# A fused attention stage: maximum transposed a slot later, its parts on another engine, inputs turned ahead of values, rows loaded nine slots ahead

### What is the reference?

```python
# x, ctx: (128, 128, 256); 16 heads of 16; mask: (128, 1, 1, 128)
q = split_heads(layernorm(x) @ Wq.T + bq)
k = split_heads(ctx @ Wk.T + bk)
v = split_heads(ctx @ Wv.T + bv)
scores = einsum('bhqd,bhkd->bhqk', q, k) / sqrt(16)
scores = where(mask == 0, -1e9, scores)
attn = softmax(scores, axis=-1)
x = x + tanh(g_xattn[0]) * (merge_heads(attn @ v) @ Wo.T + bo)
# then layernorm(x) and its 8 routing logits for the experts
```

### What does the change do?

It does four things. The maximum of batch s is transposed at the head of slot s, not at the end of slot s-1, and into `pvbank` in place of `fbank`; the weighing of batch s-1, which writes `pvbank`, waits for the copy `nm`. The two parts of the maximum are made by GpSimd and not by VectorE. TensorE turns the inputs ahead of projecting the values, and ScalarE copies them in that order. The rows of x are loaded nine slots ahead, on four semaphores of their own, without the wait that the context's load keeps; and VectorE's statistics of the new and of the finished batch are interleaved.

```diff
--- before.py
+++ after.py
@@ -155,18 +155,18 @@
     return mm
 
 
-AHEAD_LOAD, AHEAD_STATS, AHEAD_TURN, AHEAD_V = 8, 7, 6, 2
+AHEAD_ROW, AHEAD_LOAD, AHEAD_STATS, AHEAD_TURN, AHEAD_V = 9, 8, 7, 6, 2
 
 
 def slots(eng, n):
 
 
-    for s in range(-AHEAD_LOAD, 4):
+    for s in range(-AHEAD_ROW, 4):
         yield s, s % 4, s // 4
-    with eng.Fori(1, n // 4 - 2) as j:
+    with eng.Fori(1, n // 4 - 3) as j:
         for r in range(4):
             yield 4 * j + r, r, j
-    for s in range(n - 8, n + 2):
+    for s in range(n - 12, n + 2):
         yield s, s % 4, s // 4
 
 
@@ -185,6 +185,7 @@
         self.pair = 2 * j + k // 2
         self.buf = (k // 2) % 2
         self.quad = j + k // 4
+        self.turn = k % 4
 
 
 def cross_attention(nc, ctx, K):
@@ -357,7 +358,8 @@
     mv1, mv2, ve1, ve2 = sb("mv1", [P, 2]), sb("mv2", [P, 2]), sb("ve1", [P, 1]), sb("ve2", [P, 1])
     rs1, sh1, rs2, sh2 = sb("rs1", [P, 1]), sb("sh1", [P, 1]), sb("rs2", [P, 1]), sb("sh2", [P, 1])
 
-    ld = [sem("ld0"), sem("ld1")]
+    rowl = [sem(f"row{i}") for i in range(4)]
+    ctxl = [sem("ctx0"), sem("ctx1")]
     stl = [sem("stack0"), sem("stack1")]
     negd = [sem("neg0"), sem("neg1")]
     zeroed = sem("zeroed")
@@ -438,12 +440,14 @@
                     sp.dma_start(qst[base:base + 2, at.buf, :, at.half * P:(at.half + 1) * P],
                                   nm[tt * H:(tt + 1) * H, :]).then_inc(negd[at.half], 16)
 
+            def load_row(at):
+                sp.dma_start(row(at.b), K.x[bass.ds(at.b, 1)].rearrange("a p d -> p (a d)")).then_inc(rowl[at.turn], 16)
+
             def load(at):
                 if not first(at.b, 2):
                     sp.wait_ge(tin, at.b - 1)
-                sp.dma_start(row(at.b), K.x[bass.ds(at.b, 1)].rearrange("a p d -> p (a d)")).then_inc(ld[at.half], 16)
                 sp.dma_start(cin[:, at.half, :], K.ctx[bass.ds(at.b, 1)].rearrange("a p d -> p (a d)")
-                             ).then_inc(ld[at.half], 16)
+                             ).then_inc(ctxl[at.half], 16)
                 zr = E * K.cap // n
                 sp.dma_start(K.parts[bass.ds(at.b * zr, zr), :].rearrange("r d -> (r d)").rearrange("(p k) -> p k", p=P),
                              zeros[:, :]).then_inc(zeroed, 16)
@@ -455,6 +459,8 @@
                 if r % 2 == 0 and inside(s + 2, n):
                     read_masks(Batch(r, j, 2))
                     read_stacks(s, Batch(r, j, 2))
+                if inside(s + AHEAD_ROW, n):
+                    load_row(Batch(r, j, AHEAD_ROW))
                 if inside(s + AHEAD_LOAD, n):
                     load(Batch(r, j, AHEAD_LOAD))
                 if inside(s + 1, n):
@@ -491,11 +497,23 @@
                 pool.tensor_copy(norm(b, 0), mv2[:, 0:1]).then_inc(ln2s, 1)
                 pool.tensor_copy(norm(b, 1), rs2[:, :]).then_inc(ln2s, 1)
 
+            def max_parts(b):
+                pool.wait_ge(maxs, 2 * b + 2)
+                if not first(b, 1):
+                    pool.wait_ge(ngm, b)
+                pool.sem_inc(K.passed, 1)
+                pool.tensor_copy(parts[:, :, 0, :], negm[:, :, :]).then_inc(nhi, 1)
+                pool.wait_ge(nhi, b + 1)
+                pool.sem_inc(K.passed, 1)
+                pool.tensor_tensor(parts[:, :, 1, :], negm[:, :, :], parts[:, :, 0, :], ALU.subtract).then_inc(nlo, 1)
+
             for s, r, j in slots(pool, n):
                 if inside(s - 2, n):
                     after(s - 2)
                 if inside(s + AHEAD_STATS, n):
                     front(s + AHEAD_STATS)
+                if inside(s + 1, n):
+                    max_parts(s + 1)
             pool.wait_ge(ln2s, 2 * n)
 
         @block.tensor
@@ -544,9 +562,9 @@
 
             def turn_inputs(s, at):
                 pe.wait_ge(xhs, at.b + 1)
-                pe.wait_ge(ld[at.half], 32 * (at.pair + 1))
-                if not first(s, 0):
-                    pe.wait_ge(nms, s + 1)
+                pe.wait_ge(ctxl[at.half], 16 * (at.pair + 1))
+                if not first(s, 3):
+                    pe.wait_ge(lgs, s - 2)
                 elif not first(at.b, 1):
                     pe.wait_ge(xlo, at.b)
                 for c in range(DC):
@@ -556,9 +574,11 @@
                                       K.ident[:, :])
                 mm.then_inc(tin, 1)
 
-            def weigh(at, u, buf):
+            def weigh(s, at, u, buf):
                 pe.wait_ge(exps, 2 * at.b + u + 1)
                 if u == 0:
+                    if inside(s, n):
+                        pe.wait_ge(nms, s + 1)
                     pe.wait_ge(vzs, at.b + 1)
                     if not first(at.b, 1):
                         pe.wait_ge(cos, at.b)
@@ -577,8 +597,6 @@
                 pe.wait_ge(ts, b + 1)
                 if inside(s + AHEAD_TURN, n):
                     pe.wait_ge(xlo, s + AHEAD_TURN + 1)
-                elif inside(s, n):
-                    pe.wait_ge(nms, s + 1)
                 else:
                     pe.wait_ge(lgs, b)
                 for c in range(DC):
@@ -616,28 +634,30 @@
                     mm = pe.matmul(obank[:, 0:D], coT[:, c * P:(c + 1) * P], wo[:, c, :], start=False, stop=c == DC - 1)
                 mm.then_inc(ymm, 1)
 
-            def turn_max(s, b):
+            def turn_max(b):
                 pe.wait_ge(nlo, b + 1)
-                if inside(s - 2, n):
-                    pe.wait_ge(lgs, s - 1)
-                else:
-                    pe.wait_ge(xlo, s + AHEAD_TURN + 1)
-                pe.matmul(fbank[0:2 * H, 0:P], parts[:, :, :, :].rearrange("p t l b -> p (t l b)"), identb[:, :],
+                if not first(b, 2):
+                    pe.wait_ge(cos, b - 1)
+                elif not first(b, 1):
+                    pe.wait_ge(nms, b)
+                pe.matmul(pvbank[0:2 * H, 0:P], parts[:, :, :, :].rearrange("p t l b -> p (t l b)"), identb[:, :],
                           start=True, stop=True).then_inc(ngm, 1)
 
             for s, r, j in slots(pe, n):
                 which, at = projection(s, r, j)
                 if inside(s - 1, n):
                     scores_turned(Batch(r, j, -1), 1)
+                if inside(s, n):
+                    turn_max(s)
+                if inside(s + AHEAD_TURN, n):
+                    turn_inputs(s, Batch(r, j, AHEAD_TURN))
                 if inside(s + AHEAD_V, n):
                     project_v(s, r, Batch(r, j, AHEAD_V))
-                if inside(s + AHEAD_TURN, n):
-                    turn_inputs(s, Batch(r, j, AHEAD_TURN))
                 if inside(s + 1, n):
                     scores(Batch(r, j, 1), 0)
                 if inside(s - 1, n):
-                    weigh(Batch(r, j, -1), 0, (r - 1) % 4)
-                    weigh(Batch(r, j, -1), 1, (r - 1) % 4)
+                    weigh(s, Batch(r, j, -1), 0, (r - 1) % 4)
+                    weigh(s, Batch(r, j, -1), 1, (r - 1) % 4)
                 if inside(s + 1, n):
                     scores(Batch(r, j, 1), 1)
                 if inside(s - 2, n):
@@ -650,8 +670,6 @@
                     route(s - 2)
                 if inside(s - 1, n):
                     out_project(s, s - 1)
-                if inside(s + 1, n):
-                    turn_max(s, s + 1)
 
         @block.scalar
         def _(act):
@@ -659,7 +677,7 @@
                 act.wait_ge(ngm, at.b + 1)
                 if not first(at.b, 1):
                     act.wait_ge(negd[1 - at.half], 16 * NEGS * (at.pair if at.half == 0 else at.pair + 1))
-                act.activation(nm[:, :], fbank[0:2 * H, 0:P], ACT.Copy).then_inc(nms, 1)
+                act.activation(nm[:, :], pvbank[0:2 * H, 0:P], ACT.Copy).then_inc(nms, 1)
 
             def exponents(b, u):
                 act.wait_ge(stmm, 2 * b + u + 1)
@@ -679,6 +697,8 @@
 
             def inputs_high(at):
                 act.wait_ge(tin, at.b + 1)
+                if not first(at.b, 4):
+                    act.wait_ge(vmm, at.b - 3)
                 act.activation(xT[:, at.buf, :, 0, :, at.half * P:(at.half + 1) * P],
                                fbank[:, :].rearrange("p (s c k) -> p s c k", s=2, c=DC), ACT.Copy).then_inc(xhi, 1)
 
@@ -722,10 +742,10 @@
                     max_out(Batch(r, j, 0))
                 if inside(s - 1, n):
                     exponents(s - 1, 1)
+                if inside(s + AHEAD_TURN, n):
+                    inputs_high(Batch(r, j, AHEAD_TURN))
                 if inside(s + AHEAD_V, n):
                     v_out(Batch(r, j, AHEAD_V), (r + AHEAD_V) % 4)
-                if inside(s + AHEAD_TURN, n):
-                    inputs_high(Batch(r, j, AHEAD_TURN))
                 if inside(s - 2, n):
                     normalise_out(s - 2)
                     t_out(s - 2)
@@ -743,29 +763,29 @@
             def residual(b):
                 dve.wait_ge(ymm, b + 1)
                 dve.scalar_tensor_tensor(row(b), obank[:, 0:D], g, row(b), ALU.mult, ALU.add).then_inc(xress, 1)
+
+            def stats_out(b):
```

(43 more changed lines are left out.)

### What does the profiler show before the change?

One profiled execution on the slowest core, in us unless ns is written; L12 is line 12 of the kernel. 1 busy time (PEld: TensorE's weight loads), 2 busy tenths in 40 slices (PEclk: granted clock), 3 DMA queues, 4 the chain that ended last, 5 costly groups with the idle time before them and its releaser, 6 DMA issues. The chain is left out here.

```text
span 3503.1 us, 92581 instructions
## 1 busy us (share of the span) xinstructions
PE 3002.4 (86%) x28905; PEld 2103.8 (60%) x29070; DVE 2298.8 (66%) x5092; ACT 1757.8 (50%) x3413; POOL 1077.3 (31%) x1990
## 2 busy tenths in 40 slices
PE   3999999999999811399999999988997997999998
PEld 2766767667777611166666666655664894555554
DVE  3888888889888788322222222226775337999997
ACT  1666666666666535322222222214553337888886
POOL 2222222222222147500111011007774902333333
PEclk8999999999999956699999999989998999999999
DMA  3455554455554323412222222113332552323332
GB/s 98 131 140 136 140 135 130 132 140 139 137 140 136 81 67 117 117 49 73 73 73 65 55 75 52 50 39 101 106 106 80 140 148 73 90 85 90 90 88 62
DMA packets 429002, 348.60 MB, mean 100 GB/s; under 512 B 197459, under 2 KB 404310, under 8 KB 428886
## 3 DMA queue, kind: packets, MB, share of 16 engines
q1 hardware_dynamic: 356342, 244.19, 26.9%
q10 hardware_dynamic: 56448, 54.54, 4.6%
q0 software_dynamic: 16096, 48.25, 4.4%
HBM read 164.73 MB, written 142.77 MB: 88 GB/s over the span
## 5 line engine op out<-in xcount | busy, mean ns | idle before, releaser
L1245 PE MATMUL d_hb<-d_tT,d_w 128*128 128x512 bf16 x1820 | 453.0, 384 | 145.1 <-DMA d_tT<-parts 109.0
L1303 DVE SCALAR_TENSOR_TENSOR d_hT<-d_hb,d_hT 128x512 bf16<-128x512 f32 x320 | 221.3, 691 | 540.6 <-ACT d_hT L1283 540.6
L1283 ACT ACTIVATE d_hT<-d_hb 128x512 bf16<-128x512 f32 x320 | 191.0, 597 | 546.9 <-PE d_hb L1245 546.9
L1257 PE MATMUL d_yb<-d_w,d_hT 128*128 128x256 bf16 x3840 | 458.4, 273 | 0.0
L1257 PEld LDWEIGHTS d_yb<-d_w,d_hT 128*128 128x128 bf16 x3840 | 375.8, 98 | 94.9 <-issue 0.5
L1245 PEld LDWEIGHTS d_hb<-d_tT,d_w 128*128 128x128 bf16 x1920 | 186.1, 99 | 331.3 <-issue 135.4
L758 DVE TENSOR_REDUCE a_negm<-a_s 128x8 f32<-128x1024 f32 x256 | 311.8, 1218 | 9.5 <-PE a_s L513 9.0
L669 ACT ACTIVATE a_pT<-a_st,a_maddT 128x1024 f32<-128x1024 f32 x256 | 285.2, 1114 | 18.6 <-PE a_st L527 17.6
L1867 PE MATMUL h_bank<-h_xT,h_wf 128*128 128x512 bf16 x960 | 249.9, 380 | 26.4 <-DMA h_xT<-parts 16.3
L1879 PE MATMUL h_bank<-h_wp,h_hT 128*128 128x256 bf16 x2048 | 265.1, 273 | 0.7 <-DVE h_hT L2088 0.7
L483 POOL TENSOR_SCALAR a_ve<-a_mv 128x1 f32<-128x1 f32 x128 | 24.3, 190 | 778.3 <-DVE a_mv L753 778.3
(11 more groups left out here) (291 smaller groups left out, 6473.4 us busy)
## 6 DMA issues: line engine op xcount, KB each, us to landing
stacked<-a_stg SPq DMA_DIRECT2D x256, 128.0 KB
a_qst<-stacked SPq DMA_DIRECT2D x128, 192.0 KB
a_kst<-stacked SPq DMA_DIRECT2D x128, 192.0 KB
parts<-a_zeros SPq DMA_DIRECT2D x128, 160.0 KB
eout<-d_ys ACTq DMA_DIRECT2D x40, 512.0 KB
xres<-x SPq DMA_DIRECT2D x128, 128.0 KB
a_cin<-ctx SPq DMA_DIRECT2D x128, 128.0 KB
stacked<-a_stg ACTq DMA_DIRECT2D x128, 128.0 KB, 2.3
```

The costliest lines, as they stand in the source:

```text
L1245: mm = pe.matmul(bank[:, 0:G], w1[:, ep, wp, c * FF + f * P:c * FF + (f + 1) * P], tT[:, p, tp, c, :], start=k == 0, stop=k == 5)
L1257: mm = pe.matmul(yb[s][:, 0:D], hT[:, f % RING, hp, s * P:(s + 1) * P], w2[:, ep, wp, f * D:(f + 1) * D], start=f == 0 and hp == 0 and wp ...
L1283: act.activation(hT[:, f % RING, 0, :], hb[f % 2][:, 0:G], ACT.Relu).then_inc(hh, 1)
L1303: dve.scalar_tensor_tensor(hT[:, f % RING, 1, :], hb[f % 2][:, 0:G], 0.0, hT[:, f % RING, 0, :], ALU.max, ALU.subtract).then_inc(hl, 1)
```

### How fast was the old version?

| | before |
|---|---|
| median of 3 runs | 3514.03 us (3506.92 to 3515.98) |
| profiled execution, time and span | 3505.04 us, span 3503.1 us |
| busy in the whole span | PE 86%, DVE 66%, ACT 50%, POOL 31% |
| busy in 800 to 1100 us (attention) | PE 273.92, PEld 211.31, DVE 267.00, ACT 189.09, POOL 74.14 us |
| granted TensorE clock there | 1.00 |
| moved by DMA there | 137 GB/s |

### What was expected?

A ring of TensorE and VectorE was taken to bound the attention stage; three terms sum to about 1.2 us a slot, capped at 0.8, taken as 0.5: 128 x 0.5 = 64 us, so 3450 us, 8 in 10 between 3415 and 3490.

### Did it help?

Run time went down by 2.4%.

The kernel after takes 3430.13 us (median of 4 runs, 3425.36 to 3430.59), the kernel before 3512.68 us (median of 4 in the same comparison): ratio 0.9764, 95% interval 0.9747 to 0.9781. The forecast was 3450 us. The medians lie 82.6 us apart, the two profiled executions 74.5 us (3505.04 and 3430.59 us), since the kernel before varies from 3506.92 to 3515.98 us here.

The account below looks back on a forecast made before the run.

Parts of the forecast that it names:

- The ring: Attention slot of 9.0 us: output projection, residual, values, weighing, then VectorE's context, maximum, parts, low staging, next residual set the pace.
- TensorE's wait of 0.60 us a slot: TensorE waiting for VectorE's residual before the values, 52.8 us over 88 slots; the turned inputs were to fill it.
- The three terms: Per attention slot: turning of inputs 0.53 us, maximum parts 0.33, most of the load wait's 0.32; sum about 1.2 us.
- The 0.53 us for the turning of the inputs: Turning between values and scores, 605.95 to 606.48 us, claimed to leave the ring and fill TensorE's wait.
- The two parts of the maximum: VectorE's work from 603.42 to 603.75 us, 0.33 us a slot, to be taken by GpSimd, idle 6.4 us of a slot.
- The earlier rows of x: Rows a slot earlier, without the context wait, should take most of VectorE's load wait, 0.32 us a slot on average.
- The cap: TensorE's work of 8.2 us in an attention slot of about 9.0 was to limit the gain to 0.8 us.
- the 0.5 us that gave 3450 us: Gain taken per attention slot, mostly TensorE's wait of 0.6 us: 128 x 0.5 = 64 us.
- The risk: SyncE's queue, 13 issues of 0.70 us in even slots: masked scores waiting 0.2 us beyond the gain give 3540; slower 0.05.

Follow-up runs that it names:

- VectorE's side: Kernel before with maximum parts on GpSimd, rows nine slots ahead and statistics interleaved, maximum's transposition and input order unchanged: 3431.16 us against 3506.37.
- TensorE's side: Kernel before with the maximum transposed a slot later in the other bank and inputs turned ahead of values: 3505.08 us, ratio 0.9992.

### Why the time was forecast and the reason was not

The main cause of the measured gain is that VectorE set the pace of the attention stage by itself and was relieved: of the two maximum parts, which went to GpSimd, and of the wait for late rows of x in every second slot. With only VectorE's side of the change made, the kernel took 3431.16 us; with the whole change it took 3430.13 us. With only TensorE's side made, it took 3505.08 us, where the kernel before took 3506.37 us. VectorE's side as run there also had its statistics interleaved; the whole change without that took 3430.77 us, so the interleaving is not needed for the gain. Stage time below is when the attention stage ends: at 1239.9 us before and at 1165.1 us after.

- **The ring.** The prediction said that a ring of TensorE and VectorE set the pace, and that filling TensorE's wait of 0.60 us a slot before the values' projection would bring most of the gain. This step failed. With the inputs turned ahead of the values alone, the kernel took 3506.93 us against 3509.07 (ratio 0.9995, 0.9986 to 1.0005). A wait at TensorE showed only that TensorE was ahead. The row to look for was on the other side, and it was there before the change: VectorE waited for TensorE 3.2 us in 800 and for no other engine, and 43 of the 44 slots in which the load was not late took 8.77 to 8.79 us. On the engine that sets the pace, waits for other engines were nearly absent. What it waited for were the load (28.2 us) and its own results (17.3 and 13.4 us).
- **The three terms.** The prediction added what the change takes out of a slot. The 0.53 us for the turning of the inputs was not on the path. The two parts of the maximum, put at 0.33 us a slot, 42 us in all, gave 23.5 to 27.2 us of stage time alone (1239.9 to 1216.4, and to 1212.7 us in a second kernel with the same attention code), as VectorE then came earlier to the late load and waited for it longer, 40.1 us in 800 and not 28.2. The earlier rows of x, put at 0.32 us a slot, 41 us in all, gave 13.1 us of stage time alone; TensorE went on standing idle for the residual there, and its clock dipped to 1.2 GHz eight times in 800 us, against three before. With both, and TensorE's side as in the change but no interleaving, the stage ended at 1165.3 us, against 1165.1 with the whole change. That is 74.6 us against 27.2 + 13.1 = 40.3: the two are worth more together, as each alone leaves the other's time in place. Without TensorE's side, but with the interleaving, it was 69.4 us (1239.9 to 1170.5). So neither of the two is needed for the surplus as long as the other is there; with neither, it was not measured.
- **The cap and the size.** The prediction let TensorE's work of 8.2 us limit the gain to 0.8 us a slot. This held: the slot went from 9.01 to 8.40 us, 0.61 less, and TensorE is busy 97.7% of the time in 800 to 1100 us. VectorE's relief beyond that is idle time, 68.2 us in 800. But the 0.5 us that gave 3450 us was taken from TensorE's wait of 0.6, which was worth nothing. That it lay near the measured 0.61 was luck: the cap only kept any reason from giving more than 0.8. Of the 20 us between 3450 and 3430, 14 are the 0.11 us a slot by which 0.5 was too small.
- **Interleaved statistics.** The prediction did not speak of them. Alone they made the kernel slower by 22 us (3528.77 against 3506.37), with VectorE's wait for the late load at 64.8 us in 800; taken out of the kernel after they cost nothing (3430.77 us).
- **The risk.** SyncE's queue was named as the way to a slower kernel. It did not bind: in the kernel after, TensorE waits for the stacks (`a_kst`) 4.9 us in 800, 0.6 at most; before there was no such row.

One effect beside all this was large enough to turn two gains into losses. With the parts alone moved to GpSimd the kernel took 3523.46 us, 0.4% slower than before, though its attention stage was 23.5 us shorter; with the rows alone loaded earlier it took 3516.91 us, though that stage was 13.1 us shorter. The reason lay in the last stage, which had not been edited: 35 empty instructions, which put VectorE's later code back in its old place, brought the first kernel to 3479.94 us. The second was not padded, but its last stage shows the same signs (608.9 us, 36 fetches). The Trainium skill (Runtime: NRT & Kernel Launch, section Instruction fetch mechanics) says that instructions come in blocks of 256, of which two are held, and that a taken branch to a block outside the two waits for a fetch. The trace agrees with it in kind: of VectorE's idle time with no releaser, 25.4 us in twelve pieces, six pieces of 2.6 to 3.2 us lie ahead of the first operation of a pass of the loop (the statistics `h_st`) and six of 1.5 us between two of those statistics, and the fetches between 2900 and 3450 us fell from 37 to 8 with the padding. By which boundary the loop was cut was not measured.

What stays open: what parts and rows give together with neither TensorE's side nor the interleaving, which was not run; how much of the 13 us that are missing with the rows alone loaded earlier (13.1 us of stage time for 26 expected from the slot lengths) is the clock (about 11 us, estimated from five more dips at 1.5 us a slot), and why a dip follows some of TensorE's idle times of 0.68 us and not others of the same length.

### What carries over to other kernels?

Find the pacing engine by asking which engine waits for no other one, not by taking the largest wait: a wait of 0.60 us a slot at TensorE, 91% busy, was worth nothing here, and taking 0.33 us of small instructions and the wait for a late load from VectorE, 89% busy, was worth 2.2% (ratio 0.9785). Parts of a change that work on the same engine's row of work have to be tried together as well, as one alone may show less than its share: 13.1 us of stage time here where 26 were expected. When a small edit moves the total against its own stage, compare the untouched stages first, and look for idle time by "issue" at the head of a loop and for the count of instruction fetches.

### What did the runs show of the hardware?

- The place of the code in VectorE's program cost 43.5 us of 3500: with the parts alone moved to GpSimd the last stage took 612.5 us between the first and last of VectorE's writes to its tile `hT`, with 35 empty instructions more 569.0 us. With the rows alone loaded earlier it took 608.9 us; that kernel was not padded.
- TensorE's granted clock dipped to the 1.2 GHz level in the middle of the attention stage, after an idle time of 0.68 us in the slot shown; the slot then took 10.34 us instead of 8.78. Between 200 and 1000 us the three kernels with waits of up to 0.8 us for the residual had 3, 7 and 8 dips, the eight others none.
- GpSimd takes 0.20 and 0.22 us for the two parts of the maximum (128x16), VectorE 0.17 for each.
